# Heads stage of a transformer block: the instructions of a unit reordered on all four engines, and bias factors of the value projection over 128 rows

**Profiler page.** One profiled execution on the slowest core, in us unless ns is written; L12 is line 12 of the kernel. 1 busy time (PEld: TensorE's weight loads), 2 busy tenths in 40 slices (PEclk: granted clock), 3 DMA queues, 4 the chain that ended last, 5 costly groups with the idle time before them and its releaser, 6 DMA issues. The chain is left out here.

```text
span 1401.2 us, 20473 instructions
## 1 busy us (share of the span) xinstructions
PE 1244.3 (89%) x6274; PEld 952.3 (68%) x6274; DVE 962.2 (69%) x2164; ACT 871.5 (62%) x1748; POOL 938.4 (67%) x953
## 2 busy tenths in 40 slices
PE   3999999868999999999999999999999999866977
PEld 2566688646776777767767677676776767635876
DVE  4866321267787887878878788787887878548633
ACT  1767532247777777677776777777777777724421
POOL 1533232368888788887888878888788887615442
PEclk9999999889999999999999999999999999978789
DMA  6354400001001010010100101001010001020001
GB/s 159 116 148 143 151 0 1 27 0 46 28 20 31 16 47 27 20 31 16 46 27 20 31 16 46 27 20 31 16 46 28 19 20 31 1 94 1 1 16 45
DMA packets 62667, 56.32 MB, mean 40 GB/s; under 512 B 7393, under 2 KB 50785, under 8 KB 62561
## 3 DMA queue, kind: packets, MB, share of 16 engines
q1 hardware_dynamic: 61840, 52.75, 12.6%
q10 hardware_dynamic: 720, 2.27, 0.4%
HBM read 36.13 MB, written 18.87 MB: 39 GB/s over the span
## 5 line engine op out<-in xcount | busy, mean ns | idle before, releaser
L919 POOL TENSOR_TENSOR a_g<-a_g,a_e 128x128 f32<-128x128 f32 (+7 forms) x256 | 364.4, 1424 | 69.1 <-ACT a_e L810 69.0
L801 ACT ACTIVATE a_g<-a_scores 128x128 f32<-128x128 f32 (+7 forms) x256 | 166.3, 650 | 167.4 <-PE a_scores L79 122.5
L1142 PE MATMUL a_bank<-a_wt,a_v 128*128 128x512 f32 (+3 forms) x768 | 269.1, 494 | 0.9 <-DVE a_wt L1028 0.9
L810 ACT ACTIVATE a_e<-a_e,a_nmax 128x128 f32<-128x128 f32 (+7 forms) x256 | 198.6, 776 | 71.5 <-DVE a_nmax L989 71.5
L979 DVE CUSTOM_DVE_ANT_0 a_e<-a_scores,a_g 128x128 f32<-128x128 f32 (+7 forms) x256 | 192.7, 754 | 51.0 <-issue 40.5
L1142 PEld LDWEIGHTS a_bank<-a_wt,a_v 128*128 128x128 f32 x768 | 142.0, 195 | 101.3 <-issue 81.2
L1124 PE MATMUL a_bank<-ident,a_g 128*128 128x128 f32 x1152 | 180.9, 275 | 27.6 <-ACT a_wt L848 24.0
L1008 DVE SCALAR_TENSOR_TENSOR a_rot_b<-a_bank,a_bias,a_sin 64x512 f32<-64x512 f32 x256 | 192.0, 750 | 3.7
L77 PE MATMUL a_scores<-a_qk_hi 128*128 128x512 f32 (+3 forms) x384 | 139.7, 364 | 43.9 <-DVE a_top L979 40.8
L819 ACT ACTIVATE a_e<-a_g 128x128 f32<-128x128 f32 (+7 forms) x256 | 173.0, 676 | 9.0 <-POOL a_g L919 9.0
L1124 PEld LDWEIGHTS a_bank<-ident,a_g 128*128 128x128 f32 x1152 | 136.6, 141 | 60.7 <-issue 54.9
(11 more groups left out here) (208 smaller groups left out, 2638.6 us busy)
## 6 DMA issues: line engine op xcount, KB each, us to landing
v_scr<-f_v_out SPq DMA_DIRECT2D x64, 256.0 KB, 2.4
a_v<-v_scr SPq DMA_DIRECT2D x32, 512.0 KB, 4.0
a_raw<-in_w_qkv SPq DMA_DIRECT2D x16, 385.5 KB, 3.3
acc<-in_x SPq DMA_DIRECT2D x4, 512.0 KB, 8.6
f_raw_v<-in_w_qkv SPq DMA_DIRECT2D x16, 128.0 KB, 3.5
a_raw_o<-in_w_o SPq DMA_DIRECT2D x16, 128.0 KB, 2.0
out<-acc SPq DMA_DIRECT2D x8, 256.0 KB, 2.1
f_idx<-in_idx ACTq DMA_DIRECT2D x2, 688.0 KB, 9.7
```

The costliest lines, as they stand in the source:

```text
L801: act.activation(g[:, j % 4, 0:(j + 1) * P], scores[j % 2][:, 0:(j + 1) * P], ACT.Sign).then_inc(sign_done, 1)
L810: act.activation(r, r, ACT.Exp, bias=nmax[:, w.batch, t:t + 1], scale=1.0).then_inc(exp_done, 1)
L919: pool.tensor_tensor(a, a, e[:, t % 4, 0:(t + 1) * P], ALU.mult).then_inc(mult_done, 1)
L1142: last = pe.matmul(bank[:, a:CH], v[:, w.batch, k, :], wt[c][:, k, a:CH], start=(k == 0), stop=(k == 4 * c + 3))
```

**Timings so far.**

- time, median of 3 runs: 1400.85 us (1400.79 to 1403.29)
- profiled execution, its own time: 1402.96 us
- its span in the trace: 1401.2 us
- mean granted TensorE clock: 0.968 of full speed
- TensorE matmul (PE): 1244.3 us busy, 89%
- TensorE weight load (PEld): 952.3 us, 68%
- VectorE (DVE): 962.2 us, 69%
- GpSimd (POOL): 938.4 us, 67%
- ScalarE (ACT): 871.5 us, 62%

**Task.**

```python
q = jnp.einsum('bpd,hde->bphe', resid_pre, W_Q) + b_Q     # k, v alike
q = _apply_rotary(q, cos, sin)                            # k alike
scores = jnp.einsum('bqhd,bkhd->bhqk', q, k) / ATTN_SCALE
scores = jnp.where(causal[None, None], scores, 0)
max_v = jnp.max(jnp.abs(scores), axis=-1, keepdims=True)
sgn = jnp.sign(scores)
attn_w = sgn * jnp.exp(sgn * scores - max_v)
attn = attn_w / (jnp.sum(jnp.abs(attn_w), axis=-1, keepdims=True) + 1e-06)
z = jnp.einsum('bkhd,bhqk->bqhd', v, attn)
out = jnp.einsum('bqhd,hdm->bqm', z, W_O) + b_O
```

**Patch.** Every engine's list of calls for a slot of the heads block is replaced by another, and `JOBS` with the order of the bank users on TensorE. The calls of a unit and their arithmetic stay the same; some move to another slot (for instance the score of tile 1, from a slot's end to the next slot's beginning, and on ScalarE the row sums of tiles 6 and 7). In the front block the bias of a value tile is a product of `ones_v` and `vb`; both are now read over 128 rows instead of 64, with zeros in the added rows of `vb`.

```diff
--- before.py
+++ after.py
@@ -253,7 +253,7 @@
                     act.wait_ge(val_done, T * (q - 1))
                 act.activation(wv_hi[:, q % 2, :, :], raw_v[:, :, :], ACT.Copy).then_inc(wvhi_done, 1)
                 act.wait_ge(vbraw_in, 32 * (q + 1))
-                act.activation(vb[0:64, q % 2, :], vb_raw[0:64, :], ACT.Copy).then_inc(vbhi_done, 1)
+                act.activation(vb[:, q % 2, :], vb_raw[:, :], ACT.Copy).then_inc(vbhi_done, 1)
 
             def values(n):
 
@@ -348,10 +348,10 @@
                 pool.tensor_tensor(ht_lo[0:m, i, :], h32[0:m, i % 2, :],
                                    ht_hi[0:m, i, :].bitcast(F32), ALU.subtract).then_inc(hlo_done, 1)
 
-            pool.memset(vb_raw[0:64, :], 0.0).then_inc(zeroed, 1)
-            pool.memset(bo[0:64, 0:P], 0.0).then_inc(ones_done, 1)
+            pool.memset(vb_raw[:, :], 0.0).then_inc(zeroed, 1)
+            pool.memset(bo[:, 0:P], 0.0).then_inc(ones_done, 1)
             pool.wait_ge(ones_done, 1)
-            pool.tensor_scalar(ones_v[0:64, :], bo[0:64, 0:P], 0.0, 1.0, ALU.mult, ALU.add).then_inc(ones_done, 1)
+            pool.tensor_scalar(ones_v[:, :], bo[:, 0:P], 0.0, 1.0, ALU.mult, ALU.add).then_inc(ones_done, 1)
             value_weights(0)
             pool.wait_ge(dlut_done, 1)
             pool.wait_ge(bo_in, 16)
@@ -512,7 +512,7 @@
                     pe.wait_ge(vout_done, n - 3)
                 r = slice(t * P, (t + 1) * P)
                 o = down[:, n % 4, :]
-                pe.matmul(o, ones_v[0:64, :], vb[0:64, q % 2, :], start=True, stop=False)
+                pe.matmul(o, ones_v[:, :], vb[:, q % 2, :], start=True, stop=False)
                 for kt in range(KT):
                     pe.matmul(o, xt_hi[:, kt, r], wv_hi[:, q % 2, kt, :], start=False, stop=False)
                     pe.matmul(o, xt_hi[:, kt, r], wv_lo[:, q % 2, kt, :], start=False, stop=False)
@@ -597,12 +597,10 @@
     TJ = [0, 1, 2, 3, 4, 6, 8, 10, 12]
 
 
-    JOBS = [("proj", 1, K0), ("tr", -1, 8), ("pv", -1, 0), ("tr", -1, 9), ("proj", 1, Q0),
+    JOBS = [("proj", 1, K0), ("pv", -1, 0), ("tr", -1, 8), ("tr", -1, 9), ("proj", 1, Q0),
             ("tr", -1, 10), ("tr", -1, 11), ("proj", 1, K1), ("proj", 1, Q1), ("tr", 0, 0),
-            ("pv", -1, 1), ("tr", 0, 1), ("tr", 0, 2), ("tr", 0, 3),
-            ("out", -1, 0), ("out", -1, 1), ("tr", 0, 4),
-            ("tr", 0, 5), ("out", -1, 2), ("tr", 0, 6), ("out", -1, 3),
-            ("tr", 0, 7)]
+            ("pv", -1, 1), ("tr", 0, 1), ("out", -1, 0), ("tr", 0, 2), ("out", -1, 1), ("tr", 0, 3),
+            ("tr", 0, 4), ("tr", 0, 5), ("out", -1, 2), ("tr", 0, 6), ("tr", 0, 7), ("out", -1, 3)]
 
     with ExitStack() as ctx:
         def sb(name, shape, dt=F32):
@@ -857,12 +855,12 @@
                     act.activation(z_hi[:, c * CH:(c + 1) * CH], place(w, "pv", c)[:, :],
                                    ACT.Copy).then_inc(zhi_done, 1)
 
-                total(-1, 6); weights_o_hi(-2); sign(0, 1); total(-1, 7); z_upper(-1, 0); weights_t(-1, 8); exp(0, 0)
-                sign(0, 2); qk_upper(1, 0); sign(0, 3); weights_t(-1, 10); exp(0, 1); total(0, 0); sign(0, 4)
-                exp(0, 2); qk_upper(1, 1); exp(0, 3); total(0, 1); sign(0, 5); total(0, 2); exp(0, 4)
-                z_upper(-1, 1); sign(0, 6); weights_t(0, 3); exp(0, 5); total(0, 3); weights_qk_hi(1)
-                sign(0, 7); exp(0, 6); qk_upper(1, 2); total(0, 4)
-                sign(1, 0); next_bias(1); exp(0, 7); total(0, 5); weights_t(0, 6); qk_upper(1, 3)
+                sign(0, 3); total(0, 0); qk_upper(1, 0); qk_upper(1, 1); exp(0, 1); exp(0, 2); exp(0, 3)
+                sign(0, 4); total(0, 1); weights_qk_hi(1); sign(0, 5); total(0, 2); qk_upper(1, 2)
+                z_upper(-1, 1); exp(0, 4); exp(0, 5); sign(0, 6); total(0, 3); total(0, 4); weights_t(0, 3)
+                qk_upper(1, 3); sign(0, 7); sign(1, 0); exp(0, 6); weights_t(0, 6); total(0, 5)
+                next_bias(1); weights_o_hi(-1); exp(0, 7); total(0, 6); z_upper(0, 0); sign(1, 1)
+                sign(1, 2); exp(1, 0); weights_t(0, 8); total(0, 7); weights_t(0, 10)
             qk_hi_of(0)
             bias_of()
             o_hi_of(0)
@@ -945,11 +943,11 @@
                                        qk_hi[:, w.batch, mat, r].bitcast(F32),
                                        ALU.subtract).then_inc(qklo_done, 1)
 
-                mask(0, 1); weights_o_lo(-2); rotation_sum(1, 0); denominators(-1); mask(0, 2)
-                mult(0, 0); qk_lower(1, 0); mask(0, 3); mult(0, 1); rotation_sum(1, 1); mask(0, 4)
-                rotation_sum(1, 2); qk_lower(1, 1); mult(0, 2); mask(0, 5); mult(0, 3); mult(0, 4)
-                mask(0, 6); mult(0, 5); weights_qk_lo(1); mask(0, 7); rotation_sum(1, 3); mult(0, 6)
-                mask(1, 0); qk_lower(1, 2); mult(0, 7); qk_lower(1, 3)
+                rotation_sum(1, 0); mult(0, 0); denominators(-1); mask(0, 3); rotation_sum(1, 1)
+                qk_lower(1, 0); qk_lower(1, 1); mult(0, 1); mult(0, 2); rotation_sum(1, 2); mask(0, 4)
+                mult(0, 3); mask(0, 5); rotation_sum(1, 3); weights_qk_lo(1); mult(0, 4); mask(0, 6)
+                mult(0, 5); qk_lower(1, 2); mask(0, 7); mask(1, 0); qk_lower(1, 3); mult(0, 6); mult(0, 7)
+                mask(1, 1); mask(1, 2); weights_o_lo(-1)
             qkv_lo_of(0, 2, 1)
             o_lo_of(0)
             slot(Unit(0, -1))
@@ -1059,15 +1057,13 @@
                             scalar=rec[:, w.batch, t:t + 1], in1=rows, op0=ALU.mult, op1=ALU.add)
                     last.then_inc(acc_done, 1)
 
-                weights_t(-1, 7); magnitudes(0, 0); rotate(1, K0); negate(0, 0); 
-                z_lower(-1, 0); weights_t(-1, 9); magnitudes(0, 1); rotate(1, Q0); negate(0, 1)
-                reciprocals(-1); magnitudes(0, 2); weights_t(-1, 11)
-                negate(0, 2); rotate(1, K1); magnitudes(0, 3); magnitudes(0, 4); negate(0, 3)
-                rotate(1, Q1); weights_t(0, 0); negate(0, 4)
-                magnitudes(0, 5); weights_t(0, 1); negate(0, 5); z_lower(-1, 1); weights_t(0, 2)
-                magnitudes(0, 6); add_out(-1, 0); negate(0, 6);
-                add_out(-1, 1); weights_t(0, 4); magnitudes(0, 7); weights_t(0, 5); add_out(-1, 2)
-                negate(0, 7); add_out(-1, 3)
+                weights_t(-1, 7); rotate(1, 0); negate(0, 0); z_lower(-1, 0); weights_t(-1, 9)
+                magnitudes(0, 1); rotate(1, 1); magnitudes(0, 2); weights_t(-1, 11); magnitudes(0, 3)
+                negate(0, 1); negate(0, 2); rotate(1, 2); negate(0, 3); reciprocals(-1); rotate(1, 3)
+                weights_t(0, 0); magnitudes(0, 4); magnitudes(0, 5); negate(0, 4); weights_t(0, 1)
+                negate(0, 5); z_lower(-1, 1); add_out(-1, 0); weights_t(0, 2); add_out(-1, 1)
+                magnitudes(0, 6); weights_t(0, 4); weights_t(0, 5); negate(0, 6); add_out(-1, 2)
+                magnitudes(0, 7); magnitudes(1, 0); negate(0, 7); add_out(-1, 3)
             dve.wait_ge(tables_in, 32)
             slot(Unit(0, -1))
             slot(Unit(0, 0))
@@ -1159,14 +1155,13 @@
                         last = pe.matmul(o, z_lo[:, r], wo_hi[:, :], start=False, stop=True)
                     last.then_inc(out_done, 1)
 
-                project(1, K0); transposes(-1, 8); value_product(-1, 0, 0); transposes(-1, 9)
-                project(1, Q0); score(0, 2); transposes(-1, 10); transposes(-1, 11); project(1, K1)
-                score(0, 3); project(1, Q1); score(0, 4); transposes(0, 0); value_product(-1, 1, 0)
-                transposes(0, 1); score(0, 5); value_product(-1, 1, 1); score(0, 6); transposes(0, 2)
-                transposes(0, 3); output(-1, 0); score(0, 7); output(-1, 1)
-                transposes(0, 4); score(1, 0); transposes(0, 5)
-                output(-1, 2); transposes(0, 6); score(1, 1); output(-1, 3)
-                transposes(0, 7)
+                project(1, K0); value_product(-1, 0, 0); score(0, 1); score(0, 2); transposes(-1, 8)
+                transposes(-1, 9); project(1, Q0); transposes(-1, 10); transposes(-1, 11); score(0, 3)
+                project(1, K1); project(1, Q1); transposes(0, 0); score(0, 4); value_product(-1, 1, 0)
+                transposes(0, 1); score(0, 5); value_product(-1, 1, 1); output(-1, 0); transposes(0, 2)
+                score(0, 6); output(-1, 1); transposes(0, 3); score(0, 7); transposes(0, 4)
+                transposes(0, 5); output(-1, 2); score(1, 0); transposes(0, 6); transposes(0, 7)
+                output(-1, 3)
             slot(Unit(0, -1))
             slot(Unit(0, 0))
             slot(Unit(0, 1))
```

**Estimate beforehand.** The prediction took TensorE to bound the kernel in the heads and the value projection. From 1400.85 us it took 40 us for the heads and 18 us for the bias product: 1343 us, range 1320 to 1376 us.

**After the run.** The kernel now needs 7.8% less time.

| | before | changed |
|---|---|---|
| time, median | 1400.82 us | 1291.95 us (1289.49 to 1294.79) |
| ratio | | 0.922, 95% interval 0.9194 to 0.9245 |
| profiled execution, its own time | 1402.96 us | 1293.91 us |
| its span in the trace | 1401.2 us | 1292.1 us |
| mean granted TensorE clock | 0.968 | 0.967 |

The change saves 109 us. The work is the same (20473 instructions in both traces, nearly the same busy time on VectorE and GpSimd), and so is the clock. Time went out of two places, which two sets of lines separate. First, the window that answers to the earlier trace rows: stretch, length, then busy us and instructions of PE, PEld, DVE, ACT, POOL, then clock, DMA share, GB/s.

What follows compares the result with a forecast made beforehand.

Steps and rivals of the forecast that it cites:

- The bound: Heads and value projection: TensorE bounds the kernel in both; in the heads it is busy 742 of 800 us.
- The size of the idle time: Heads, steady stretch of about 900 us: about 65 us of TensorE idle, some 2 us of each 29 us unit.
- The discount to 40 us: Heads: about 40 of the 65 us saved, since GpSimd will be nearly 90% busy and small new waits will appear.
- walk through the new lists: Heads, one unit followed: each buffer free 0.8 us or more ahead of its use, with GpSimd the tightest.
- Reading two waits as two separate costs: Heads: TensorE waits 36.6 us before a score tile and 15.8 us before transposes; the new order takes aim at both.
- The bias product: Value projection: 128 rows remove most of 25 us extra over 64 tiles; 18 us counted, as decoding may take part back.
- The strongest way to the other side: Heads: GpSimd's waits stretch the unit by 1 us, and decoding holds the front: about 1415 us; slower given 0.06.

**Why the prediction was wrong, and where it was right.**

**The outcome and its main cause.** The kernel went from 1400.8 to 1292.0 us. Its main cause is that the heads' four lists of calls now fit each other so that TensorE hardly ever waits: it was busy 742 of 800 us in the steady stretch and is busy 799.5, and a unit (one head of one batch entry) takes 26.89 us instead of 29.57, mean over the heads. That makes 87 us, and the bias product over 128 rows makes the other 22, both read from where the stages start in the two traces; no run has the new lists with the 64-row product. The forecast was 1343 us (range 1320 to 1376), 58 us of the 109.

**The bound: right.** TensorE was named as what bounds the heads and as what could be won from, with 65 us of idle time. TensorE had lost about 2.6 us a unit in waits, and the steady unit became 2.54 us shorter; busy time over the whole kernel stayed within 2 us on VectorE and GpSimd.

**The size of the idle time: too small.** The 65 us were read from busy and idle time. A wait behind a matmul is shown shorter than it is, since the modelled tail of that matmul runs on into it: the wait shown as 0.61 us was 0.78 us by the distance of the starts. By starts TensorE lost about 2.6 us a unit, not 2.1. Some 0.45 us x 31 units, 14 us, were missing, and another 8 or so came from the filling and the last units, which the forecast left out (4.2 us to the first copy of a value product; the last unit alone fell from 27.6 to 22.7 us).

**The discount to 40 us: the failed step.** The term of the sum that failed is the 40 us for the heads, which measured 87. The forecast took 40 of the 65 us "since GpSimd will be nearly 90% busy and small new waits will appear". GpSimd did become 91% busy (731.5 of 800 us), and nothing came of it: TensorE had a single wait of 0.5 us in 800. The forecast's own walk through the new lists had found every buffer free 0.8 us or more ahead of its use, with GpSimd the tightest, and by that walk nothing was to be taken off. The walk itself was too rosy: in one unit of the changed kernel's trace (600 to 627 us) six buffers come free less than 0.8 us ahead, the tightest by 0.27 us, where ScalarE ends the copy of transpose job 8 at 621.64 us and TensorE begins those of job 11 at 621.91 us; VectorE frees the others 0.5 to 0.7 us ahead. But none comes late, and that is what counted: where every release comes before its use, the bound engine's idle time goes to nothing, and a high busy share of another engine was no reason to take off a third. This step is 25 of the 47 us between 40 and 87, the undersized idle time 14, the edges of the stage the rest. By that slack of 0.27 us (an estimate), 0.3 us more on ScalarE ahead of the copy would have brought a wait back.

**Reading two waits as two separate costs: it didn't hurt here, but it was wrong.** The forecast spoke of two waits of TensorE, 36.6 us before the score of tile 1 and 15.8 us before transposes whose bank ScalarE empties, as if the order had to cure these. Moving just that score to its new place left the time unchanged (1403.98 against 1401.26 us, ratio 0.9999 to 1.0025) and the unit in the steady middle of the heads too (29.27 against 29.26 us); the wait came back before other jobs. Moving just ScalarE's copy forward gave 6.6 us, and the unit fell to 28.99 us. Both moves gave 7.8 us, and with two more calls moved on VectorE it was 8.9 us, at units of 28.98 and 28.99 us: the moves beyond ScalarE's copy shortened the unit no further. So the longest wait was not on the path that set the unit and the shorter one was, until after 0.27 us the next path took over. In all three kernels with the copy moved the second query projection came 16.0 us after GpSimd's product of tile 5, which points to one path through GpSimd's list; GpSimd worked there for 7 us without a gap while its list kept a buffer's release behind the 2.14 us product of tile 6. The other way round, with VectorE's magnitudes of tile 7 put back ahead of two releases in the changed kernel, it took 1347.0 us, 55 us more. TensorE's new list alone made the kernel before 54 us slower, the other three lists without it 113 us slower. So the gain needs TensorE's list together with others. The experiments' own theory, one chain from the score of tile 7 with few gates, fell as well: it expected 1331 and 1335 to 1355 us where 1393 and 1393 came. How few moves would have been enough is open; no smaller set than the whole was found.

**The bias product: right, a little small.** The 0.40 us of extra time around the 64-row product were read from the distances of starts (0.32, 0.43 and 0.34 us against 0.23), 25 us over 64 tiles. With this part alone the kernel took 1376.58 us, 24.7 us less; in the whole change the front gave 22.0 us. The forecast kept only 18 for fear that the decoding of weights on VectorE and ScalarE would hold the front. In the changed kernel's profile it did so once: a product waited 2.75 us for bias factors that VectorE made behind decoding, and behind that idle time TensorE ran for 3.4 us at a granted clock of 0.5. The heads began at 249.93 us there and at 246.83 us with the bias product alone changed, where that stop is missing, so it cost about 3 us.

**Why the 64-row shape cost it.** Its load of weights started 0.36 us after the load before it had ended, together with its own matmul, and the 128-row load behind it had 0.25 us of idle time before it; with 128 rows throughout, each load starts with the matmul ahead of it and is hidden. By the Trainium skill, "TensorE: Matmul & The Clock Gate", section "Step-by-step: what each phase is for", loads are pulled ahead of running matmuls when their row groups don't conflict or they go to the background buffer. The trace agrees for the 128-row loads among their like, and shows the 64-row load not pulled ahead. The Trainium skill, "TensorEngine Tiling (Array Packing)", section "Key Properties", says that "Changing tiling mode (not just tile) drains the TensorE"; no run here reads the mode itself, only the 0.40 us.

**The strongest way to the other side: not seen.** The forecast had 1415 us if GpSimd's fixed order stretched the unit by 1 us. In the changed kernel no wait of TensorE in 800 us was for GpSimd. Lists that don't fit can cost more than that, as the two partial reorderings with 1454.6 and 1513.1 us show, but TensorE waited there mostly for VectorE and ScalarE.

**What to carry to other kernels.**

In a software-pipelined ring of engines with fixed lists (each waits for the others' work of this unit or the last), judge a new order as a whole: sum the bound engine's work by distances of starts, and if every release comes before its use, expect the period to fall to that sum, without a discount for the other engines' busy shares. Don't price its waits one by one: the longest may lie beside the path that sets the period, and behind the path that is mended stands the next of nearly the same length (here 29.26, then 28.99 us). Compare the steady period of two trials and not only where the wait shows; an equal period says that the move changed nothing that counts. Don't expect part of a new set of lists to give part of the gain. When TensorE bounds the stage, try giving a matmul with fewer contraction rows the row count of its neighbours, padded with zeros.

**What the runs showed of the hardware.**

- A matmul of 512 columns with 64 contraction rows between such matmuls with 128 cost 0.63 us in all instead of 0.23: its load of weights wasn't hidden behind the matmul ahead, nor was that of the 128-row matmul behind it. Padding it to 128 rows with zeros saved 24.7 us over 64 such products.
- Idle time of TensorE in the profile came out too short, by the modelled tail of the matmul ahead: 0.61 us shown where 0.78 us were lost behind a 512-column matmul, 1.72 us shown behind a transpose where the starts told of about 2.0 us.
- Four engines could be kept busy to 100% (TensorE), 91% (GpSimd), 88% (VectorE) and 80% (ScalarE) of the time at once, with waits of TensorE of 0.5 us in 800.
